# Degree one-hots laid out in planes, the statistics of x moved ahead of the edges' columns, and one table store on ScalarE's queue

**Profiler page.** How to read it: one execution, slowest core, us unless ns; L and a number is a source line. 1 busy time by engine, 2 the same in 40 slices (tenths; PEclk the granted TensorE clock), 3 DMA queues, 4 the chain that set the end, 5 groups by cost and what they waited for, 6 DMA issues and landing times.

```text
span 1089.0 us, 16055 instructions
## 1 busy us (share of the span) xinstructions
PE 941.4 (86%) x5193; PEld 803.0 (74%) x5193; DVE 784.1 (72%) x2069; ACT 607.9 (56%) x1050; POOL 535.6 (49%) x567
## 2 busy tenths in 40 slices
PE   2951767799999899749689999999999999899897
PEld 1850646577777788547678888888888888787797
DVE  6886687866875886458667786787778687666554
ACT  3636887888991221152553646554554555566564
POOL 7502777777656777257625653565467632000000
PEclk9965999999999999969899999999999999999998
DMA  6208734443336474243222223223223411100000
GB/s 187 98 7 267 220 98 131 116 136 116 107 96 193 141 243 125 75 121 102 80 85 78 79 72 104 65 77 105 84 81 93 147 49 30 49 1 1 20 1 15
DMA packets 65424, 106.15 MB, mean 97 GB/s; under 512 B 10111, under 2 KB 49494, under 8 KB 65342
## 3 DMA queue, kind: packets, MB, share of 16 engines
q0 software_dynamic: 23520, 64.26, 20.4%
q1 hardware_dynamic: 41822, 40.87, 11.7%
HBM read 88.78 MB, written 16.31 MB: 96 GB/s over the span
## 4 chain that ended last, share of the span: by engine, by line
PE 57%; DVE 22%; ACT 8%; issue 5%; POOL 3%; DMA 3%; DVEq 0%; SPq 0%; ACTq 0%; POOLq 0%
PE psH L1161 18%; PE psE L1035 13%; PE psY L1161 8%; PE psY L1055 6%; PE psY L1073 4%; ACT hid L875 4%; PE psH L1065 3%; POOL ring L669 3%; DVE onehot L1550 2%; DMA ring<-table,srcs 2%; DVE hid_lo L1828 2%; ACT hid_hi L878 2%; PE psN L1115 2%; DVE acc L1902 2%; DVE stats L1622 1%
## 5 line engine op out<-in xcount | busy, mean ns | idle before, releaser
L669 POOL DMA_INDIRECT ring<-table,srcs x490 | 499.4, 1019 | 343.8 <-PE psE L1035 171.6
L1035 PE MATMUL psE<-ring,onehot 128*128 128x256 f32 x980 | 268.2, 389 | 46.1 <-DMA ring<-table,srcs 38.0
L875 ACT ACTIVATE hid<-psH,hid_b,hid_s 128x512 f32<-128x512 f32 (+2 forms) x224 | 162.7, 726 | 182.7 <-PE psH L1161 159.1
L1828 DVE TENSOR_TENSOR hid_lo<-hid,hid_hi 128x512 fp32r<-128x512 f32 (+2 forms) x224 | 140.2, 633 | 149.4 <-ACT hid_hi L878 149.1
L1035 PEld LDWEIGHTS psE<-ring,onehot 128*128 128x128 f32 x980 | 183.3, 193 | 81.1 <-issue 40.3
L1550 DVE TENSOR_SCALAR onehot<-iota,dm,ew 128x128 f32<-128x128 f32 x490 | 148.1, 353 | 1.7 <-issue 0.5
L1161 PE MATMUL psY<-w_hi,hid_hi 128*128 128x256 f32 x400 | 121.5, 304 | 20.4 <-DVE hid_lo L1828 20.4
L878 ACT ACTIVATE hid_hi<-hid 128x512 fp32r<-128x512 f32 (+2 forms) x224 | 131.2, 586 | 7.1
L1055 PE MATMUL psY<-early_lo,early_hi 128*128 128x100 f32 (+17 forms) x336 | 107.6, 409 | 17.3 <-DVE dense_A L1580 17.2
L1161 PE MATMUL psY<-w_hi,hid_lo 128*128 128x256 f32 x400 | 114.8, 287 | 0.0
L1161 PE MATMUL psY<-w_lo,hid_hi 128*128 128x256 f32 x400 | 114.8, 287 | 0.0
(11 more groups left out here) (265 smaller groups left out, 1496.1 us busy)
## 6 DMA issues: line engine op xcount, KB each, us to landing
ring<-table,srcs POOLq DMA_INDIRECT x490, 2.8
early_lo<-in_L_ffn_W SPq DMA_DIRECT2D x16, 256.0 KB, 8.8
hn<-in_x SPq DMA_DIRECT2D x6, 512.0 KB, 8.9
normed<-hn SPq DMA_DIRECT2D x6, 512.0 KB, 3.0
table<-agg SPq DMA_DIRECT2D x6, 512.0 KB, 5.2
h_res<-resid SPq DMA_DIRECT2D x5, 512.0 KB, 4.9
h_res<-normed SPq DMA_DIRECT2D x4, 512.0 KB, 5.2
early_lo<-table SPq DMA_DIRECT2D x1, 2048.0 KB, 10.1
```

The costliest lines, as they stand in the source:

```text
L669: p.indirect_dma_start(ring[:, m % RING, :], None, table[layer], bass.IndirectOffsetOnAxis(ap=srcs[:, col:col + 1], axis=0)).then_inc(s_ga ...
L875: a.activation(hid[:, m, 0:w], psH[:, m, 0:w], ACT.Relu, bias=hid_b[:, l, col:col + 1], scale=hid_s[:, l, col:col + 1]).then_inc(s_hid_fre ...
L1035: q.matmul(psE[:, m % 2, 0:D], onehot[:, mc % RING, :], ring[:, mc % RING, :], start=c == 0, stop=c == C - 1).then_inc(s_used, 1)
L1828: v.tensor_tensor(hid_lo[l][:, m, 0:w], hid[:, m, 0:w], hid_hi[l][:, m, 0:w].bitcast(F32), ALU.subtract).then_inc(s_hid_lo, 1)
```

**Old kernel.**

| | us |
|---|---|
| median of 3 runs | 1090.21 (1089.81 to 1090.54) |
| the profiled execution, its own time | 1090.9 |
| its span | 1089.0 |
| span of which TensorE (PE) is busy | 941.4 (86%) |
| VectorE (DVE) busy | 784.1 (72%) |
| ScalarE (ACT) busy | 607.9 (56%) |
| GpSimd (POOL) busy | 535.6 (49%) |
| first gather begins | 98.43 |

**Task.**

```python
# N = 3125 nodes, D = 256, E = 50000 edges sorted by dst, 8 experts
def gnn(x, src, dst, edge_weight, W1, b1, g1, be1, W2, b2, g2, be2):
    ew = clip(abs(edge_weight), 1e-6, None)
    deg = segment_sum(ew, dst, num_segments=N) + 1.0      # degrees
    dis = rsqrt(deg)
    h = x
    for W, b, g, be in ((W1, b1, g1, be1), (W2, b2, g2, be2)):
        h_res = h
        xw = h @ W
        msg = (dis[src] * ew * dis[dst])[:, None] * xw[src]
        agg = segment_sum(msg, dst, num_segments=N) + (dis * dis)[:, None] * xw + b
        h = relu(layernorm(agg, g, be)) + h_res
    return h

x = x + gnn(layernorm(x), src, dst, edge_weight, ...)
f = layernorm(x)
w = softmax(f @ Wr + br)                                  # gates of 8 experts
# each expert: two layers with batch norm and relu, then Wo; summed with the gates
x = x + sum_e w[:, e] * (relu(bn(relu(bn(f @ W1[e] + b1[e])) @ W2[e] + b2[e])) @ Wo[e] + bo[e])
```

**Change tried.** The one-hots, the weighted one-hots and the split weights are stored with the 392 columns innermost (`[128, 16, 392]` where they were `[128, 392, 16]`). The one-hots are compared with a constant, one plane for each value, 24 instructions in all for all columns at once, and no longer against an iota in four batches; the weights are still multiplied in four batches. TensorE reads the operands of a column at a step of 784 bytes. VectorE takes all statistics of x ahead of the edges' columns, and ScalarE takes the second root behind the third pair. TensorE's degree batches stand one pair apart from each other, ahead of the last pairs, and the matmul of the spans follows them. The sixth of the seven table blocks is stored from ScalarE's queue.

```diff
--- before.py
+++ after.py
@@ -302,12 +302,11 @@
     acol = pre_sb("acol", [128, CH], BF16)
     bcol = pre_sb("bcol", [128, CH], BF16)
     wrest = pre_sb("wrest", [128, CH])
-    oh_a = pre_sb("oh_a", [128, CH, 8], BF16)
-    oh_b = pre_sb("oh_b", [128, CH, 16], BF16)
-    ohw = pre_sb("ohw", [128, CH, 8, 3], BF16)
-    ew3 = pre_sb("ew3", [128, CH, 3], BF16)
+    oh_a = pre_sb("oh_a", [128, 8, CH], BF16)
+    oh_b = pre_sb("oh_b", [128, 16, CH], BF16)
+    ohw = pre_sb("ohw", [128, 8, 3, CH], BF16)
+    ew3 = pre_sb("ew3", [128, 3, CH], BF16)
     iota_i = pre_sb("iota_i", [128, T], I32)
-    iota_b = pre_sb("iota_b", [128, 16], BF16)
     iota_pi = pre_sb("iota_pi", [128, 1], I32)
     iota_p = pre_sb("iota_p", [128, 1])
     xstat = pre_sb("xstat", [128, BT, 6])
@@ -494,8 +493,10 @@
         for b, (s, n) in enumerate(XB):
             if b % 2 == 0:
                 sp.wait_ge(s_t1_dve, b // 2 + 1)
+            elif b < len(XB) - 2:
+                sp.wait_ge(s_t1_act, sum(m for _, m in XB[1:b + 1:2]))
             else:
-                sp.wait_ge(s_t1_act, sum(m for _, m in XB[1:b + 1:2]))
+                continue
             sp.dma_start(rows(table[0], s, n), agg_t[:, s:s + n, :]).then_inc(s_t1_out, 16)
         sp.wait_ge(s_t1, sum(n for _, n in XB))
         sp.dma_start(gW_sb[:, :, :], gW[1].rearrange("(k p) n -> p k n", p=128)).then_inc(s_gw_in, 16)
@@ -713,23 +714,22 @@
         act.wait_ge(s_ew_in, 32)
         a.activation(lew[:, ROW:2 * ROW], lew[:, 0:ROW], ACT.Abs).then_inc(s_abs, 1)
         a.activation(iota[:, :], iota_i[:, :], ACT.Copy).then_inc(s_early_act, 1)
-        a.activation(iota_b[:, :], iota_i[:, 0:16], ACT.Copy).then_inc(s_early_act, 1)
         a.activation(iota_p[:, :], iota_pi[:, :], ACT.Copy).then_inc(s_early_act, 1)
         act.wait_ge(s_cols, 1)
         a.activation(in_groups(dcol), by_column(psE[:, 0, :]), ACT.Copy).then_inc(s_early_act, 1)
         act.wait_ge(s_cols, 2)
         a.activation(in_groups(ew), by_column(psE[:, 1, :]), ACT.Copy).then_inc(s_early_act, 1)
-        a.activation(ew3[:, :, 0].rearrange("p (g c) -> p g c", c=C), by_column(psE[:, 1, :]), ACT.Copy).then_inc(s_early_act, 1)
+        a.activation(ew3[:, 0, :].rearrange("p (g c) -> p g c", c=C), by_column(psE[:, 1, :]), ACT.Copy).then_inc(s_early_act, 1)
         x_root(0, 0, first_half)
         for p in range(len(XP) + 2):
             if p < len(XP):
-                if XP[p][0] == first_half:
-                    x_root(1, first_half, NT)
                 x_norm(p)
             if 0 <= p - 1 < len(XP):
                 x_columns(p - 1)
             if p >= 2:
                 x_rows(p - 2)
+            if p == 2:
+                x_root(1, first_half, NT)
         act.wait_ge(s_hn_out, 16 * len(XB))
         zeros = dense_A[:, :, :].rearrange("p j d -> p (j d)")
         hn_f = hn[:, :, :].rearrange("p j d -> p (j d)")
@@ -755,6 +755,9 @@
         for s, n in XB[1::2]:
             for t in range(s, s + n):
                 a.activation(agg_t[:, t, :], agg_t[:, t, :], ACT.Copy, scale=dis[:, t:t + 1]).then_inc(s_t1_act, 1)
+        act.wait_ge(s_t1_act, sum(n for _, n in XB[1::2]))
+        s, n = XB[-2]
+        a.dma_start(rows(table[0], s, n), agg_t[:, s:s + n, :]).then_inc(s_t1_out, 16)
         act.wait_ge(s_var_par, 1)
         a.activation(hid_s[:, :, :], par_T[:, :, 4, :], ACT.Sqrt, bias=eps[:, 1:2]).then_inc(s_sqrt_par, 1)
         act.wait_ge(s_cols, 4)
@@ -966,14 +969,14 @@
 
         def degrees(batch):
 
-            pe.wait_ge(s_oh_b, batch + 1)
+            pe.wait_ge(s_oh_b, 1)
             pe.wait_ge(s_ohw, batch + 1)
             if batch == 2:
                 pe.wait_ge(s_srcs, 1)
             for g in range(batch * PER_BATCH, (batch + 1) * PER_BATCH):
                 for c in range(C):
                     col = g * C + c
-                    last = q.matmul(deg_bank(g), oh_b[:, col, :], ohw[:, col, :, :].rearrange("p a k -> p (a k)"),
+                    last = q.matmul(deg_bank(g), oh_b[:, :, col], ohw[:, :, :, col].rearrange("p a k -> p (a k)"),
                                     start=c == 0, stop=c == C - 1)
             last.then_inc(s_deg1, 1)
 
@@ -981,13 +984,15 @@
         sources()
         x_pairs(6, 8)
         degrees(0)
-        x_pairs(8, 10)
+        x_pairs(8, 9)
         degrees(1)
-        x_pairs(10, len(XP))
+        x_pairs(9, 10)
+        degrees(2)
+        x_pairs(10, 11)
+        degrees(3)
+        x_pairs(11, len(XP))
+        spans()
         x_times_w(len(XP) - 1)
-        spans()
-        degrees(2)
-        degrees(3)
         pe.wait_ge(s_deg1_sb, 1)
         for j in range(8):
             last = q.matmul(psY[:, 1, 320:320 + G], shift16[:, 112 - 16 * j:240 - 16 * j], deg1[:, :, j],
@@ -1281,17 +1286,17 @@
 
 
         def destinations():
-            dve.wait_ge(s_early_act, 4)
+            dve.wait_ge(s_early_act, 3)
             pre(v.tensor_scalar(dint[:, :], dcol[:, :], 15, None, ALU.bitwise_and))
             pre(v.tensor_copy(bcol[:, :], dint[:, :]))
             pre(v.tensor_scalar(dint[:, :], dcol[:, :], 4, 7, ALU.arith_shift_right, ALU.bitwise_and))
             pre(v.tensor_copy(acol[:, :], dint[:, :]))
 
         def weights():
-            dve.wait_ge(s_early_act, 6)
-            pre(v.tensor_tensor(wrest[:, :], ew[:, :], ew3[:, :, 0], ALU.subtract))
-            pre(v.tensor_copy(ew3[:, :, 1], wrest[:, :]))
-            pre(v.tensor_tensor(ew3[:, :, 2], wrest[:, :], ew3[:, :, 1], ALU.subtract))
+            dve.wait_ge(s_early_act, 5)
+            pre(v.tensor_tensor(wrest[:, :], ew[:, :], ew3[:, 0, :], ALU.subtract))
+            pre(v.tensor_copy(ew3[:, 1, :], wrest[:, :]))
+            pre(v.tensor_tensor(ew3[:, 2, :], wrest[:, :], ew3[:, 1, :], ALU.subtract))
 
         def sources():
             dve.wait_ge(s_src_in, 32)
@@ -1337,7 +1342,6 @@
 
         def x_rstd(h, first, last):
             ts = slice(first, last)
-            dve.sem_inc(s_var_x, 1)
             dve.wait_ge(s_sqrt_x, h + 1)
             rsqrt(pre, rstd[:, ts], mv[:, ts, 1], LN_EPS, newton[:, ts])
             pre(v.scalar_tensor_tensor(nmr[:, ts], mv[:, ts, 0], -1.0, rstd[:, ts], ALU.mult, ALU.mult))
@@ -1347,31 +1351,40 @@
             pre(v.copy_predicated(nmr[:, ts], odd[:, ts], nil))
             dve.sem_inc(s_rstd_x, 1)
 
-        def degree_onehots(batch):
-            cols = slice(batch * PER_BATCH * C, (batch + 1) * PER_BATCH * C)
+        def degree_onehots():
+
+            for value in range(16):
+                last = v.tensor_scalar(oh_b[:, value, :], bcol[:, :], float(value), None, ALU.is_equal)
+            last.then_inc(s_oh_b, 1)
+            for value in range(8):
+                last = v.tensor_scalar(oh_a[:, value, :], acol[:, :], float(value), None, ALU.is_equal)
+            pre(last)
+
+        def degree_weights(batch):
+
             w = PER_BATCH * C
-            v.tensor_tensor(oh_b[:, cols, :], bcol[:, cols].unsqueeze(2).broadcast_to([128, w, 16]),
-                            iota_b[:, :].unsqueeze(1).broadcast_to([128, w, 16]), ALU.is_equal).then_inc(s_oh_b, 1)
-            pre(v.tensor_tensor(oh_a[:, cols, :], acol[:, cols].unsqueeze(2).broadcast_to([128, w, 8]),
-                                iota_b[:, 0:8].unsqueeze(1).broadcast_to([128, w, 8]), ALU.is_equal))
-            v.tensor_tensor(ohw[:, cols, :, :], oh_a[:, cols, :].unsqueeze(3).broadcast_to([128, w, 8, 3]),
-                            ew3[:, cols, :].unsqueeze(2).broadcast_to([128, w, 8, 3]), ALU.mult).then_inc(s_ohw, 1)
+            cols = slice(batch * w, (batch + 1) * w)
+            v.tensor_tensor(ohw[:, :, :, cols], oh_a[:, :, cols].unsqueeze(2).broadcast_to([128, 8, 3, w]),
+                            ew3[:, :, cols].unsqueeze(1).broadcast_to([128, 8, 3, w]), ALU.mult).then_inc(s_ohw, 1)
 
         for b in range(4):
             x_stats(b)
+        dve.sem_inc(s_var_x, 1)
         x_rstd(0, 0, sum(n for _, n in XB[:4]))
-        destinations()
-        weights()
-        degree_onehots(0)
-        sources()
         for b in range(4, len(XB)):
             x_stats(b)
+        dve.sem_inc(s_var_x, 1)
+        destinations()
         x_rstd(1, sum(n for _, n in XB[:4]), NT)
-        degree_onehots(1)
+        weights()
+        sources()
+        degree_onehots()
+        degree_weights(0)
+        degree_weights(1)
         tiles_and_sources()
-        degree_onehots(2)
+        degree_weights(2)
+        degree_weights(3)
         spans()
-        degree_onehots(3)
 
 
         gmin, gmax, span, tile_g, late, r = (gnum[:, n, :] for n in range(6))
```

**Effect.** New time over old: 1.0091, so slower.

The change made the kernel slower: 1100.82 us (1099.66 to 1101.91, 4 runs) against 1090.38 us before (1089.81 to 1091.57, 4 runs), a ratio of 1.0091 with a 95% interval of 1.0077 to 1.0105. The profiled execution took 1100.06 us with a span of 1098.2 us, 9.2 us longer than before. All busy shares are within one percentage point of those before, so the totals don't show the loss; the stretch of the change does.

The account below looks back on a forecast made before the run. The prediction took TensorE to become the bound of the opening: 42.75 + 10.4 + 9.0 + 2.0, with 0.5 for the matmul, gives 64.7 us. The kernel: 1090.2 - 2.8 - 0.4 = 1087.0 us, range 1084.8 to 1090.3.

Parts of the forecast that it names:

- four batches at 2.6 us each: On TensorE ahead of the matmul of the spans: the four degree batches keep 2.6 us each, 10.4 us in the sum.
- That TensorE would become the bound: In the opening, VectorE would be through with the spans near 52 us, but TensorE would hold their read until 64.7.
- The rate expected of its multiply: On VectorE in the opening: contiguous 16-bit operands would halve the multiply's 2.61 us for 2,352 elements.
- the estimate of 0.17 us: On VectorE in the opening: about 0.17 us for each of the 24 planes, an estimate that no profile row showed.
- The rest of the sum on TensorE: From 42.75 us, besides the batches: four pairs 9.0 us, last transposes and products 2.0, matmul of the spans 0.5.
- the forecast gain: At VectorE's read of the spans: 64.7 us in place of 67.46, 2.8 us sooner, and the rest of the chain moves along.
- The way to the other side that was named: TensorE reads one-hots 784 bytes apart: batches go from 2.6 to 4.2 us, adding 6.4; kernel 1093.4 us; slower had chance 0.12.
- The store on ScalarE's queue: At the table store: both last blocks issued some 1.3 us sooner, but transfers overlap and loads move up; 0.4 us gained.
- the steps between the spans and the scaling: Behind the read of the spans: the rest of the chain moves with the read, 2.8 us sooner.
- That a shift of the first gather carries to the end: All gathers wait for the first 84 us, inputs to scaled table; a shift there was taken to carry to the end.

**Why the prediction was wrong.**

The prediction was 1087.0 us, slightly faster than the 1090.2 before, in a range of 1084.8 to 1090.3; the kernel took 1100.8.

**The main cause: TensorE reads operands whose elements lie 784 bytes apart at a slower rate, and TensorE was the new bound.** A batch of 98 small matmuls (16 stationary, 24 moving columns, 16-bit) went from 2.62 to 4.66 us. With the step cut from 784 to 8 bytes, and all else kept but for a multiply in three instructions on VectorE, the batch took 2.62 us again and the kernel took 1.0001 (0.9986 to 1.0015) of the time before, where the changed one took 1.0091. So the step accounts for the net loss, to within 1.5 us. In the traces it accounts for 8.5 of the 9.6 us by which the first gather was late: with the 8-byte step it began 1.1 us later than before. This was the term of the sum that failed: four batches at 2.6 us each, counted as 10.4 us on the new bound. They took 4 x 4.59, start to start, which is 8.0 us more.

The cost lies in the reads, not in the work around them. The last two batches ran while VectorE stood idle (it waited 20.91 us for the matmul of the spans) and took as long as the first two, so contention with it is out. The clock is out too: before the change, the last two batches took 2.86 and 2.62 us at a granted clock of 0.50 (1.2 GHz), and of the changed ones the last three took 4.66 us at 1.00 (2.4 GHz). The windows of the last two batches, changed kernel first, then the kernel before (window, us, busy time and count of PE, PEld, DVE, ACT, POOL; then the granted clock, the DMA share and GB/s):

```profile
59.50:64.10 4.60, 4.60 (x99) 4.51 (x98) 0.00 (x0) 1.57 (x3) 0.00 (x0) 1.00 0.32 114
66.40:71.00 4.60, 4.60 (x99) 4.51 (x98) 0.00 (x0) 1.08 (x2) 0.00 (x0) 1.00 0.10 32
```

```profile
62.90:65.70 2.80, 2.72 (x99) 2.57 (x98) 2.77 (x3) 2.80 (x3) 0.00 (x0) 0.50 0.02 6
67.70:70.30 2.60, 2.60 (x98) 2.49 (x98) 2.26 (x11) 0.00 (x0) 1.09 (x3) 0.50 0.03 6
```

With only the moving operand at the wide step a batch took 4.6 us, with only the stationary one 3.3 us: the moving operand sets the pace, and the cost of the other hides behind it. The Trainium skill, in "SBUF — State Buffer", section "Specifications (TRN2)", says that SBUF has lines of 16 bytes, that full bandwidth needs at least two hits per line, and that each crossing to a new line pays a penalty. By that rule an 8-byte step (two elements per line) is free and a 784-byte step (one per line) isn't; the runs at 8 bytes (2.6 us) and at 784 (4.66 us) agree. No run here tried the steps between, so they don't tell this rule from another cost of a wide step.

**That TensorE would become the bound** was right. VectorE was through with the spans at 55.2 us (predicted near 52), and waited. The rate expected of its multiply on 16-bit elements side by side came too: 1.34 us where it took 2.61. The compares with a constant, each of which fills one plane of 392 columns, took more than the estimate of 0.17 us: 0.25 us for each of the first sixteen, 0.18 us for each of the other eight. The Trainium skill, in "VectorE: DVE Perf Modes", section "The perf-mode tier table (the rule you actually need)", puts `tensor_tensor` on bf16 operands in SBUF at twice the base rate; the trace agrees with 2.61 / 1.34 = 1.95.

**The rest of the sum on TensorE** was short by 2.6 us in the changed kernel. The sum ran from the first batch over four batches, four pairs of tiles and the last products to the matmul of the spans: predicted end 64.7 us, measured 76.1 less 0.8 by which that whole profile began later, which is 10.6 us more, 8.0 of them in the batches. The first batch began 0.9 us later than assumed, since it now waits for all 24 compares (1.75 us of waiting on TensorE, which had come to it sooner). The next pair ran at a granted clock of 0.64 and took 3.52 us in place of 2.32. The last 0.5 us are small differences, 0.3 of them in the matmul of the spans (0.8 us where 0.5 was counted). This second error would have sunk the forecast gain without any cost of the step: with the 8-byte step the spans were read at 67.60 us, as before (67.46), and not at 64.7. A gain of 2.8 us, worked out from a chain without waits at full clock, was used up by a first batch that began 1.4 us later than the sum had it (44.12 us against 42.75) and one slow pair behind it (3.57 us against 2.26).

**The way to the other side that was named**, reads at the 784-byte step that bring a batch to 4.2 us and the kernel to 1093.4 us, had the mechanism and was given little weight (0.12 for slower). Its size was short: a batch took 4.66 us and not 4.2. It was added to a gain that never came.

**The store on ScalarE's queue** was counted as 0.4 us won and cost 0.44 us. Measured from the begin of VectorE's scaling, the last transfer did begin 1.4 us earlier, but it took 7.2 us to land in place of 5.3. The DMA engines were full either way: their share is 1.03, at 327 GB/s, from 88 to 97 us before the change, and 1.02, at 318 GB/s, from 97 to 106 us after. SyncE's next load was issued at 101.25, 7.43 us behind the begin of the scaling where it had been 8.79; that this load is what the stores share the engines with was not tried by itself. Scaling to first gather took 13.80 us before, 14.25 us changed, and 13.81 us with the store alone put back. The prediction let the steps between the spans and the scaling move along unchanged; they took 17.71 us where they took 17.17, and 17.72 us in the kernel before with only the statistics and the second root moved. What makes them longer is open.

**That a shift of the first gather carries to the end** holds to about 2 us. The changed kernel's first gather was 9.6 us late and its end 9.2. With the 8-byte step the gather was 1.1 us late and the end 0.2. The changed kernel with both operands laid out by column again (elements side by side for TensorE, as before) was 3.2 us late at the first gather and 5.1 at the end, with a lower granted clock in a stretch far behind (0.91 against 1.00 in the 20 us from 363 us).

**What to carry to other kernels.**

A layout has two sides. Before turning one for the engine that writes it, price what the reader pays: here VectorE's 16-bit rates were real (2.61 to 1.34 us), and TensorE gave back more than they brought, since its small matmuls went from 2.6 to 4.7 us for 98. A blocked layout (four columns innermost, 8-byte step for the reader) nearly kept both rates (2.6 us for a batch, 1.5 for its multiply), and even so the kernel only took the time of before. And when a change moves the bound to another engine, sum that engine's new chain with the wait at its head, and allow for a stretch at the lower clock.

**What the runs showed of the hardware that I had not expected.**

- The costs of the two operands don't add, as if their fetches overlapped: 2.6 us for 98 matmuls with both by column, 3.3 with the stationary one at the 784-byte step, 4.6 with the moving one, 4.66 with both.
- TensorE's clock fell to 1.2 GHz for part of a batch and of the pair behind it (granted clock 0.63 to 0.68 over the pair, which took 3.4 to 3.6 us in place of 2.3). TensorE had waited 1.1 to 1.8 us just ahead of the batch in the changed kernel, with the 8-byte step, with the stationary operand alone in planes (at the 784-byte step) and with the store put back; it had waited 2.3 us with both operands by column, and not at all with the moving operand alone in planes. With the stationary operand alone in planes two more pairs, behind the third and the fourth batch, ran at 0.57 with no wait ahead. Before the change, the clock fell behind a pause of 2.1 us (from 60.05 to 62.18) and stood at 0.50 from 64 us to the end of the degree batches. Behind a wait of 0.41 us, in the kernel before with only the statistics moved, it stayed at 1.00. What brings the fall is not settled by these runs.
- The eight planes of the 8-wide one-hot took 1.45 us behind GpSimd's last setup work, and 2.69 us when they began beside it (in the kernel with only the moving operand in planes, GpSimd's work ended at 39.6 us):

```profile
37.15 2.69 DVE L1359 TENSOR_SCALAR oh_a<-acol 128x392 bf16<-128x392 bf16 x8
```

  The extra time is seen beside GpSimd's work in these two runs; no run here separates the two by itself.
